# Expert stage: the next tile's rows turned by VectorE in 32x32 squares instead of by TensorE

### What is the reference?

```python
xn = _layernorm(x)                      # 8 x 512 tokens of 256
x = x + attn(xn) + ffn(xn)
# ffn: E = 8 experts, the best 2 of each token, D = 256, H = 1024, all in float32
logits = xf @ Wr + br
masked = jnp.where(logits >= thresh, logits, -jnp.inf)
weights = jax.nn.softmax(masked, axis=-1)
h = jax.nn.gelu(jnp.einsum('td,edh->eth', xf, W1) + b1[:, None, :], approximate=False)
expert_out = jnp.einsum('eth,ehd->etd', h, W2) + b2[:, None, :]
out = jnp.einsum('etd,te->td', expert_out, weights)
```

### What does the change do?

A later tile's rows are placed by four DMAs, one for each 32 partitions, so that each 32x32 square of rows and features lies on 32 partitions (`gblk`); a fifth DMA brings the weights and numbers (`gtok`). One VectorE transpose turns all 24 squares of each partition group (`turn_rows`), and ScalarE and VectorE split the result from SBUF. The order of the features in a partition changes with it, and W1 is laid out to match. The first tile is still turned by TensorE, from rows whose features seven DMAs have put into the new order. `ffn2` of a full tile takes the last two chunks of the first two blocks later, its third block sums in another bank, and `ffn1` drops a wait for that bank.

```diff
--- before.py
+++ after.py
@@ -184,6 +184,9 @@
     gxh = sb_at("gxh", [P, KT, T], F32R, r_xt)
     gxl = sb_at("gxl", [P, KT, T], F32R, r_xt + 3 * KB)
     grow = sb_at("grow", [P, SUB, ROWW], F32, r_xin)
+    gblk = sb_at("gblk", [P, T // 32, KT, 32], F32, r_xin)
+    gtok = sb_at("gtok", [P, SUB, E + 8], F32, r_xin + 3 * KB)
+    gx32 = sb_at("gx32", [P, T // 32, KT, 32], F32, r_xin + 8 * KB)
     h32 = sb_at("h32", [P, MT, T], F32, r_wt)
     hh = sb_at("hh", [P, MT, T], F32R, r_qd)
     hl = sb_at("hl", [P, MT, T], F32R, r_qd + 12 * KB)
@@ -217,7 +220,7 @@
     ATT_LAST = [NUM, DEN, WK[0], WK[1]]
     PROJ_LAST = [WK[1], WK[0]]
     COUNT = NUM
-    Y_BANK = [NUM, DEN, F[3]]
+    Y_BANK = [NUM, DEN, WK[0]]
 
     sem = nc.alloc_semaphore
 
@@ -298,6 +301,7 @@
     grow_ld = sem("grow_ld")
     grow_free = sem("grow_free")
     gx_full = sem("gx_full")
+    gx_turned = sem("gx_turned")
     gxh_rdy = sem("gxh_rdy")
     gxl_rdy = sem("gxl_rdy")
     h_full = sem("h_full")
@@ -316,6 +320,8 @@
     STEPS_AT = {19: (0, 1, 2), 21: (3,), 23: (4, 5, 6), 24: (7,), 25: (8,), 26: (9, 10), 29: (11,)}
     PIECES, PIECE = 4, 1024
     TURN = 2
+    FIRST_ROWS_INC = 16 * 7
+    ROWS_INC = 16 * 5
     STACK_INC = 16 * 12
     SENT_INC = 16 * NT * 2
     MORE_INC = 16 * NT * (E - 2)
@@ -426,10 +432,24 @@
         sp.wait_ge(f_full, 32 * NB - 16)
         sp.dma_start(wraw[:, 0:2048], experts[0][:, 0:2048]).then_inc(w1_ld, 16)
 
+        def load_first_rows():
+            sp.wait_ge(grow_free, 1)
+            for s in range(SUB):
+                for k in range(KT):
+                    sp.dma_start(grow[:, s, k * P:(k + 1) * P].rearrange("p (i a) -> p i a", a=32),
+                                 xg[s * P:(s + 1) * P, 0:D].rearrange("p (i k a) -> k p i a", k=KT, a=32)[k]).then_inc(grow_ld, 16)
+            sp.dma_start(grow[:, :, W_COL:W_COL + E + 8],
+                         xg[0:T, W_COL:W_COL + E + 8].rearrange("(s p) c -> p s c", p=P)).then_inc(grow_ld, 16)
+
         def load_rows(g, first):
+
             sp.wait_ge(grow_free, g + 1)
-            sp.dma_start(grow[:, :, :],
-                         xg[bass.ds(first, T), :].rearrange("(s p) c -> p s c", p=P)).then_inc(grow_ld, 16)
+            tile = xg[bass.ds(first, T), :]
+            for i in range(4):
+                sp.dma_start(gblk[32 * i:32 * i + 32, :, :, :].rearrange("b j k a -> b j (k a)"),
+                             tile[:, 64 * i:64 * i + 64].rearrange("(j b) c -> b j c", b=32)).then_inc(grow_ld, 16)
+            sp.dma_start(gtok[:, :, :],
+                         tile[:, W_COL:W_COL + E + 8].rearrange("(s p) c -> p s c", p=P)).then_inc(grow_ld, 16)
 
         def row_of(e, t):
 
@@ -452,7 +472,7 @@
 
         sp.wait_ge(pad_st, 16)
         sp.wait_ge(sent, SENT_INC * NB)
-        load_rows(0, 0)
+        load_first_rows()
         sp.dma_start(wraw[:, 2048:4096], experts[0][:, 2048:4096]).then_inc(raw_ld, 16)
         store_o(NB - 2)
         load_xres(NB - 1)
@@ -608,10 +628,9 @@
                                WOh[:, g, :], WOl[:, g, :], g == 0, g == 1)
             last.then_inc(proj_full, 1)
 
-        def rows_T(g):
-
-            pe.wait_ge(grow_ld, 16 * g + 16)
-            pe.wait_ge(grow_free, g + 1)
+        def first_rows_T():
+
+            pe.wait_ge(grow_ld, FIRST_ROWS_INC)
             for k in range(KT):
                 for s in range(SUB):
                     last = nc.tensor.transpose(WK[k][:, s * P:(s + 1) * P],
@@ -780,7 +799,7 @@
                     pe.wait_ge(o_rdy, 2 * b + 2)
                     attend(b, 0, ATT_LAST)
                 if u == 27:
-                    rows_T(0)
+                    first_rows_T()
                 if u == 28:
                     attend(b, 1, ATT_LAST)
                 if u == 31:
@@ -846,13 +865,11 @@
         final_iteration(NB - 1)
 
 
-        def ffn1(g, w, m, n=SUB, first=False):
+        def ffn1(g, w, m, n=SUB):
 
             w1 = [t[w][:, 0:2048].rearrange("p (k h) -> p k h", k=KT) for t in (wh, wl)]
             hid = slice(m * P, (m + 1) * P)
             pe.wait_ge(gelu, MT * g + m + 1)
-            if m == 3 and not first:
-                pe.wait_ge(y_rdy, SUB * g + SUB)
             for k in range(KT):
                 last = mm3(F[m % 4][:, 0:n * P], w1[0][:, k, hid], w1[1][:, k, hid],
                            gxh[:, k, 0:n * P], gxl[:, k, 0:n * P], k == 0, k == KT - 1)
@@ -878,22 +895,18 @@
             pe.wait_ge(gxl_rdy, g + 1)
             for m in range(MT):
                 ffn1(g, w, m, n)
-            rows_T(g + 1)
+            for chunks in (range(MT - 2), range(MT - 2, MT)):
+                for s in range(2):
+                    ffn2(g, w, s, chunks, outputs=SUB - n + 1 if s == n - 1 else 1)
             if n == SUB:
-                for s in range(n):
-                    ffn2(g, w, s)
-            else:
-
-                for chunks in (range(MT - 2), range(MT - 2, MT)):
-                    for s in range(n):
-                        ffn2(g, w, s, chunks, outputs=1 if s < n - 1 else SUB - n + 1)
+                ffn2(g, w, SUB - 1)
 
 
         def ffn1_last(m):
 
             if m < 4:
                 pe.wait_ge(feat, 32 * NB - 3 + m)
-            ffn1(0, 0, m, first=True)
+            ffn1(0, 0, m)
 
         pe.sem_inc(y_full, SUB)
         pe.wait_ge(w1_rdy, 1)
@@ -917,7 +930,6 @@
         ffn2(0, 0, 0, range(MT - 2, MT))
         ffn2(0, 0, 1)
         pe.wait_ge(o_rdy, 2 * NB + 2)
-        rows_T(1)
         ffn2(0, 0, 2)
 
         def tile_number(r, i):
@@ -1031,10 +1043,16 @@
             A(st_w[:, :, :], STATE[:, :].rearrange("p (h c) -> p h c", c=32), ACT.Copy,
               scale=1.0 / DOWN).then_inc(state_rdy, 1)
 
-        def rows_hi(g):
-            act.wait_ge(gx_full, g + 1)
+        def first_rows_hi():
+            act.wait_ge(gx_full, 1)
             for k in range(KT):
                 A(gxh[:, k, :], WK[k][:, 0:T], ACT.Copy).then_inc(gxh_rdy, 1)
+
+        def rows_hi(g):
+
+            act.wait_ge(gx_turned, g)
+            for k in range(KT):
+                A(gxh[:, k, :].rearrange("p (j b) -> p j b", b=32), gx32[:, :, k, :], ACT.Copy).then_inc(gxh_rdy, 1)
 
         def iteration(b, first=False):
             for u in range(32):
@@ -1109,7 +1127,7 @@
                 if u == 25:
                     weights_hi(0, 0, 1)
                 if u == 26:
-                    rows_hi(0)
+                    first_rows_hi()
                 if u == 27:
                     weights_hi(0, 0, 2)
                 if u == 28:
@@ -1429,18 +1447,36 @@
             V.tensor_tensor(o_sb[:, 2 * i:2 * i + 2, :], banks[i][:, :].rearrange("p (n d) -> p n d", d=D),
                             xres[:, 2 * i:2 * i + 2, :], ALU.add).then_inc(o_rdy, 1)
 
+        def first_rows_lo():
+
+            for k in range(KT):
+                dve.wait_ge(gxh_rdy, k + 1)
+                last = V.tensor_tensor(gxl[:, k, :], WK[k][:, 0:T], f32(gxh[:, k, :]), ALU.subtract)
+            last.then_inc(gxl_rdy, 1)
+
+        def first_rows_tokens():
+
+            V.tensor_copy(wnext[:, :, :], grow[:, :, W_COL:W_COL + E])
+            V.tensor_copy(inext[:, :], grow[:, :, TOK_COL]).then_inc(grow_free, 1)
+
+        def turn_rows(g):
+
+            dve.wait_ge(grow_ld, FIRST_ROWS_INC + ROWS_INC * g)
+            V.transpose(gx32[:, :, :, :].rearrange("p j k b -> p (j k b)"),
+                        gblk[:, :, :, :].rearrange("p j k a -> p (j k a)")).then_inc(gx_turned, 1)
+
         def rows_lo(g):
 
             for k in range(KT):
                 dve.wait_ge(gxh_rdy, KT * g + k + 1)
-                last = V.tensor_tensor(gxl[:, k, :], WK[k][:, 0:T], f32(gxh[:, k, :]), ALU.subtract)
+                last = V.tensor_tensor(gxl[:, k, :].rearrange("p (j b) -> p j b", b=32), gx32[:, :, k, :],
+                                       f32(gxh[:, k, :]).rearrange("p (j b) -> p j b", b=32), ALU.subtract)
             last.then_inc(gxl_rdy, 1)
 
         def rows_tokens(g):
 
-            dve.wait_ge(grow_ld, 16 * g + 16)
-            V.tensor_copy(wnext[:, :, :], grow[:, :, W_COL:W_COL + E])
-            V.tensor_copy(inext[:, :], grow[:, :, TOK_COL]).then_inc(grow_free, 1)
+            V.tensor_copy(wnext[:, :, :], gtok[:, :, 0:E])
+            V.tensor_copy(inext[:, :], gtok[:, :, TOK_COL - W_COL]).then_inc(grow_free, 1)
 
         def iteration(b, first=False, ahead=True):
             for u in range(32):
@@ -1531,7 +1567,7 @@
                 if u == 22:
                     tile_table()
                 if u == 26:
-                    rows_lo(0)
+                    first_rows_lo()
                 if u == 12:
                     dve.wait_ge(s_b1, 16)
                     V.tensor_copy(b1c[:, 0, :], b1T[:, 0:MT]).then_inc(b1_rdy, 1)
@@ -1686,13 +1722,17 @@
                 outputs(g, e, s)
 
         def tile(g, e, t, w, next_weights=False):
-            for q in range(MT // 2):
-                hidden_lo(g, q)
+            hidden_lo(g, 0)
+            hidden_lo(g, 1)
```

(12 more changed lines are left out.)

### Where does the old version spend its time?

How to read it: one execution, slowest core, us unless ns; L and a number is a source line. 1 busy time by engine, 2 the same in 40 slices (tenths; PEclk the granted TensorE clock), 3 DMA queues, 4 the chain that set the end, 5 groups by cost and what they waited for, 6 DMA issues and landing times.

```text
span 719.9 us, 17721 instructions
## 1 busy us (share of the span) xinstructions
PE 698.1 (97%) x5632; PEld 616.8 (86%) x5633; DVE 491.1 (68%) x1281; ACT 477.8 (66%) x879; POOL 222.1 (31%) x165
## 2 busy tenths in 40 slices
PE   8899999999999998999999999999999999999995
PEld 4666777777776867599999999999999999999995
DVE  8889989898989879675457654455764444566442
ACT  5687978788888886974666644476664445676441
POOL 2313241415060504603432232232224222323222
PEclk9999999999999999999999999999999999999998
DMA  8856474747474647536446353243636223353321
GB/s 261 204 164 173 98 228 107 225 109 225 110 225 110 198 112 231 199 146 190 85 61 186 70 164 49 47 77 53 185 68 169 45 46 71 74 155 52 53 45 23
DMA packets 44037, 91.64 MB, mean 127 GB/s; under 512 B 6897, under 2 KB 30193, under 8 KB 41729
## 3 DMA queue, kind: packets, MB, share of 16 engines
q1 hardware_dynamic: 28258, 59.36, 29.7%
q0 software_dynamic: 13872, 18.75, 14.9%
q10 hardware_dynamic: 1872, 13.11, 5.0%
HBM read 39.32 MB, written 26.67 MB: 92 GB/s over the span
## 4 chain that ended last, share of the span: by engine, by line
PE 83%; DVE 7%; issue 3%; ACT 3%; SPq 1%; DMA 1%; POOLq 0%; DVEq 0%; ACTq 0%
PE F L481 11%; PE F L483 11%; PE F L482 11%; PE NUM L481 4%; PE NUM L482 4%; PE NUM L483 4%; PE DEN L555 4%; PE DEN L482 3%; PE DEN L481 3%; PE DEN L483 3%; PE F L543 3%; PE F L537 3%; PE WK L481 2%; PE WK L617 2%; PE WK L483 2%
## 5 line engine op out<-in xcount | busy, mean ns | idle before, releaser
L1164 ACT ACTIVATE h<-F,b1c 128x384 f32<-128x384 f32 x200 | 112.5, 575 | 155.2 <-PE F L483 147.1
L1830 POOL DMA_INDIRECT out<-ysb,icur x75 | 118.8, 1584 | 290.5 <-DVE ysb L1673 275.7
L1650 DVE TENSOR_TENSOR hl<-h,hh 128x768 fp32r<-128x768 f32 x100 | 95.8, 958 | 144.6 <-ACT hh L1168 144.4
L1009 ACT ACTIVATE e_ring<-F 128x512 f32<-128x512 f32 x256 | 146.1, 622 | 36.1 <-PE F L537 33.0
L481 PE MATMUL F<-gxh,wh 128*128 128x384 f32 (+1 forms) x400 | 128.8, 322 | 0.6 <-issue 0.5
L483 PE MATMUL F<-gxh,wl 128*128 128x384 f32 (+1 forms) x400 | 128.0, 320 | 0.0
L482 PE MATMUL F<-gxl,wh 128*128 128x384 f32 (+1 forms) x400 | 128.0, 320 | 0.0
L1771 POOL DMA_INDIRECT xg<-rows,slots x64 | 63.7, 996 | 174.7 <-PE F L537 142.0
L1408 DVE SCALAR_TENSOR_TENSOR kp<-F,e_ring 128x512 f32<-128x512 f32 x128 | 82.6, 680 | 11.7 <-PE DEN L555 6.1
L1408 DVE SCALAR_TENSOR_TENSOR qp<-F,e_ring 128x512 f32<-128x512 f32 x128 | 85.2, 683 | 5.4 <-ACT e_ring L1009 4.1
L1168 ACT ACTIVATE hh<-h 128x768 fp32r<-128x768 f32 x100 | 84.7, 847 | 3.3
(11 more groups left out here) (244 smaller groups left out, 1569.8 us busy)
## 6 DMA issues: line engine op xcount, KB each, us to landing
wraw<-experts ACTq DMA_DIRECT2D x12, 1024.0 KB, 6.4
grow<-xg SPq DMA_DIRECT2D x26, 408.0 KB, 3.3
Sk<-kdh SPq DMA_DIRECT2D x64, 128.0 KB, 2.4
Sq<-qdh SPq DMA_DIRECT2D x64, 128.0 KB
xin<-x SPq DMA_DIRECT2D x8, 512.0 KB
Sk<-kdl SPq DMA_DIRECT2D x32, 128.0 KB, 2.4
Sq<-qdl SPq DMA_DIRECT2D x32, 128.0 KB
xres<-x SPq DMA_DIRECT2D x8, 512.0 KB
```

The costliest lines, as they stand in the source:

```text
L1009: A(e_ring[:, u % 4, :], F[u % 4][:, :], ACT.Exp, bias=EXP_BIAS, scale=1.0 / DOWN).then_inc(exp_done, 1)
L1164: A(h32[:, m, :], F[m % 4][:, 0:T], ACT.Gelu, bias=b1c[:, w, m:m + 1]).then_inc(gelu, 1)
L1650: V.tensor_tensor(hl[:, 2 * q:2 * q + 2, :], h32[:, 2 * q:2 * q + 2, :], f32(hh[:, 2 * q:2 * q + 2, :]), ALU.subtract).then_inc(hl_rdy, 1)
L1830: pool.indirect_dma_start(out, bass.IndirectOffsetOnAxis(icur[:, s, :], 0), ysb[:, s, :], None, bounds_check=last_token, compute_op=ALU.ad ...
```

### How fast was the old version?

| what | value |
| --- | --- |
| time, median of 3 runs | 721.08 us (721.05 to 722.2) |
| the profiled execution | 721.98 us, span 719.9 us |
| TensorE (PE) busy | 698.1 us, 97% |
| VectorE (DVE) busy, ScalarE (ACT) busy | 491.1 us, 68%; 477.8 us, 66% |
| busy from 500 to 560 us: PE, DVE, ACT | 60.00, 36.89, 36.49 us |
| granted TensorE clock from 440 to 680 us | 1.00 |
| PE waits from 285 to 440 us | 0.8 us and 0.7 us, both for VectorE's `qp` |
| PE waits from 430 to 715 us | 0.5 us, "issue" |
| transposes of rows on PE (L617) | 156, six a tile |
| `ffn2` matmuls of one kind: first block, third block | 200, 144: 25 tiles of 8 chunks, 18 of them full |
| load `grow<-xg` | 408 KB, 3.3 us from issue to landing |
| all DMA packets; under 512 bytes | 44,037; 6,897 |

### Faster or slower?

Faster: a run takes 1.0% less time than it did.

The changed kernel takes 713.72 us (713.34 to 715.95), the kernel before 721.07 us: a ratio of 0.9899, 95% interval 0.9888 to 0.9911, 7.35 us or 1.0% faster. The two profiled executions are 8.6 us apart (721.98 and 713.34 us; spans 719.9 and 711.2 us), and what follows accounts for the spans.

A forecast was written before the change was run, and what follows sets the result against it. The prediction took TensorE, running back to back, to bound the expert stage. From 721.1 us it took 11 for full tiles, added 0.5 for short tiles and 3 for the first tile's load: 713.5 us, range 707 to 721.5.

The forecast's parts named there:

- 0.65 us a full tile, 17 x 0.65 = 11 us: Full expert tiles after the first: six transposes (0.57 us) and a 0.08 us late product leave TensorE's stream, saving 11 us.
- the busy stream: Expert stage: TensorE runs back to back and bounds it; nothing else is waited for.
- Short tiles gain nothing: Seven short tiles: transposes fill a wait before chunk 4; without them TensorE arrives 0.6 us earlier and waits.
- the 0.96 the prediction set for it: VectorE's new transpose in short tiles: about as long as the 0.96 us subtraction, with 0.86 us between low halves.
- 0.1 us lost a short tile: Seven short tiles: VectorE's transpose slightly exceeds its room, losing up to 0.1 us each, 0.5 us in all.
- The first tile's small packets come 3 us late: First tile's load: 3,456 packets in seven transfers take 9 to 13 us plus issues; TensorE stalls about 3 us.
- a price of 40 to 60 ns a packet: First tile's load: assumed cost of each of 3,456 packets on 16 engines, giving 9 to 13 us.
- gave the first tile no gain: First full tile, around the last attention batch: turned squares come a step later, so no gain counted.
- The rival, that the five small loads come late in most tiles, 727 us: Later tiles' 256-byte transfers exceed 10 us, the turn comes late, TensorE loses about 0.8 us a tile; chance of slower 0.13.

### Why was the prediction right, and where its steps were not?

**The main cause.** The kernel became 7.35 us faster because six transposes a tile left TensorE's stream, and at the same time the second product of a full tile was put in an order that leaves no wait in the hole. A typical full tile fell from 17.61 to 16.95 us, and 17 of them give 10.4 us in the spans. Neither half does this by itself. With one further edit in all four variants, another form of the two or three loads for each expert on TensorE's sequencer, the kernel took 727.4 us as before the change, 727.4 with the new order alone, 727.5 with VectorE's transpose alone, and 717.6 with both. That edit costs the kernel before 5.8 us and the changed one 3.9 us, so the 9.8 us between these two are more than the change gives without it.

**"0.65 us a full tile, 17 x 0.65 = 11 us": the size held, the reason was incomplete.** The prediction took the busy stream as proof that nothing stood behind it, and did not mention the order of the second product. But the low half of the last two chunks ended only 0.15 us before TensorE came for it, so the transposes were covering a wait. With the old order put back, the changed kernel took 9.8 us more: TensorE waited at chunk 6 in each of the 17 full tiles, and they took 301.7 us together instead of 290.7, as much as with the transposes (301.8). That the term came out is to that extent luck: the change carried the reordering, which the working did not count.

**"Short tiles gain nothing": right, and for the reason given.** None of the seven became shorter by more than 0.04 us, and TensorE has a new wait for the low half of chunks 4 and 5, 3.7 us in seven tiles. With other work put ahead of chunk 4 in short tiles that wait was gone, and the kernel took 713.8 us instead of 717.6 (both with the other form of loads). The transpose by VectorE took 0.97 us, close to the 0.96 the prediction set for it, and fits between two low halves. The DVE page of the Trainium skill (Vector Engine (DVE) Microarchitecture Reference, 3.8 The reshape front-end and per-opcode configuration) says the transposing array sustains one element per cycle per lane; the trace agrees so far as 768 elements take 0.97 us, as an elementwise instruction of that size takes 0.96.

**"0.1 us lost a short tile": the size is near, the cause is another.** Five short tiles lost nothing; two lost 0.40 and 0.36 us. Both follow a tile in which VectorE also prepares the next expert's weights. One of them starts at 506.66 us in the trace after, and ScalarE's timeline there shows why:

```profile
506.95 0.36 ACTq L353 DMA_DIRECT2D wraw<-experts  x1
507.47 0.34 ACTq L354 DMA_DIRECT2D wraw<-experts  x1
508.21 1.05 ACT L1182 ACTIVATE h<-F,b1c 128x384 f32<-128x384 f32 x2 [3.89 <-PE F L503]
```

ScalarE issues the next weight loads once VectorE is done with the weights. Before, in the same tile, the two issues began at 509.76 and 510.27 us, around the tile's beginning at 510.02, and the first gelu came 1.05 us after that beginning. After, the tile begins 3.36 us earlier and the issues only 2.8 us: they fall 0.3 and 0.8 us into the tile, and the first gelu comes 1.55 us into it. In two full tiles VectorE's work on the weights shows as a wait of TensorE for them, and these tiles gained 0.36 and 0.25 us less than the others. Both are read from the traces alone; no run tested them. The first of the two waits:

```profile
634.04 0.43 PE L501 MATMUL F<-gxh,wh 128*128 128x384 f32 x1 [0.20 <-DVE wl L1582]
```

**"The first tile's small packets come 3 us late": wrong.** This is the step that failed: a price of 40 to 60 ns a packet for packets of 128 bytes, for which no row of such packets stood. The first tile's transposes started at 293.55 us, 0.18 us earlier than before, and TensorE did not wait for the load. With one load in place of the seven the kernel took 716.85 us against 717.62 (both with the other form of loads), intervals overlapping, so at most about 0.8 us hangs on it; in the traces 0.4 us of the difference are there before the first of these packets is issued. What such packets cost can be read from the queue around this load. From 281 to 303 us it moved the same bytes in both kernels; packets, MB and share of 16 engines, in the kernel before:

```profile
q1 hardware_dynamic: 1376, 3.96, 48.1%
```

and in the changed kernel:

```profile
q1 hardware_dynamic: 4544, 3.96, 64.9%
```

That is 169 and 228 us of engine time in 22 us of 16 engines, so 3,168 more packets cost 59 us, 19 ns each (the queue's average there, large packets included, is 50 ns). In the expert stage, with packets of 256 and 64 bytes, the cost is less still. From 440 to 700 us in the kernel before:

```profile
q1 hardware_dynamic: 8000, 8.36, 10.9%
```

and in the changed kernel:

```profile
q1 hardware_dynamic: 33600, 8.36, 15.8%
```

A share of 16 engines over 260 us is 453 us of engine time before and 657 us after, so on the queue's average 57 ns a packet before and 20 ns after; each of the 25,600 added packets cost 8 ns for the same bytes. The DMA page of the Trainium skill (DMA: Bandwidth & Descriptors, Why small descriptors are slow (HBM only)) names a fixed overhead of about 3 cycles per packet as one of two causes of the cost of small ones. The trace agrees in kind, small packets cost more per byte, here 45% more for all of this queue.

**What was not counted: the second tile starts late.** The prediction gave the first tile no gain. In fact the second tile started 0.74 us later, and 0.93 us later when counted from the load of weights that SyncE issues at 283.73 us before and at 283.54 us after. The first product of the second tile had to wait 1.35 us for the low half of its rows, because VectorE first turns them, ScalarE then makes the high half, and VectorE the low one, with no other work left for TensorE. Whether an earlier turn would save this was not tested. VectorE there, from the turn to the low half:

```profile
323.00 0.97 DVE L1465 STREAM_TRANSPOSE gx<-gblk 128x768 f32<-128x768 f32 x1
324.55 1.03 DVE L1472 TENSOR_TENSOR gxl<-gx,gxh 128x384 fp32r<-128x384 f32 x2 [0.59 <-ACT gxh L1055]
```

**The rival, that the five small loads come late in most tiles, 727 us,** did not happen. VectorE never waited for them. The shortest room between the first issue and the turn is in the second tile, issued at 325.92, turned at 332.59, 6.7 us, and the turn started right behind the low half ahead of it.

**The sum.** Forecast: -11 + 0.5 + 3 = -7.5 us. In the spans: -10.4 + 0.8 + 0.7 = -8.9. The medians moved 7.35 us. The forecast of 713.5 us met 713.7 partly by luck: the 3 us of a stall that did not come made up for 1.6 us by which the rest of the sum came out worse and for the 1.3 us between the medians and the profiled pair.

### What carries over to other kernels?

An engine that is never idle can still hide a wait: compare when its next operand becomes ready with when it is read, before counting the time of work that is to be taken away from in front of it. Here the margin was 0.15 us in full tiles and 0.1 us in short ones, and the removal paid only where other work was moved into the hole. When a stage gets shorter, look for the chains that ran beside it with little to spare, here the next expert's weights.

### What was not expected of the hardware?

Two or three loads of a register for each expert, on TensorE's own sequencer, written in another form with the same limits and without the note that skips their check at run time, cost 5.8 us in the kernel before and 3.9 us in the changed one (721.6 to 727.4, 713.7 to 717.6), seen as waits of up to 1.2 us on "issue", most of them at an expert's first product. And cutting 1,088-byte packets into pieces of 256 and 64 bytes, 25,600 more packets in 260 us, raised the queue's share of the 16 engines only from 10.9% to 15.8%.
